# Graph attention with slots of two octs: the slot tiles split by partition, the weight matrix block-diagonal, five whole products for the sums

### What is the reference?

```python
x = x + conv_block(layernorm(x), edges)            # graph attention, then a GELU MLP
x = x + ffn(layernorm(x))                          # shared MLP + 2 of 4 experts

# graph attention, 8 heads of C = 32
q, k, v = [(x @ W.T + b).reshape(n, 8, 32) for W, b in ...]
e = (edge_attr @ We.T).reshape(-1, 8, 32)
alpha = sum(q[dst] * (k[src] + e), axis=-1) / sqrt(C)
ex = exp(alpha - segment_max(alpha, dst)[dst])
alpha = ex / (segment_sum(ex, dst)[dst] + 1e-16)
out = segment_sum((v[src] + e) * alpha[..., None], dst)
```

### Which lines change?

An oct no longer takes two and a half tiles. Each of the five tiles of a slot holds 64 edges of the first oct in partitions 0 to 63 and 64 of the second in 64 to 127: edge 5p + t of an oct stands in partition p of tile t. Its five indices then lie side by side in a row of 20 bytes, and no tile is joined from two loads. The scores stand in columns 0 to 319 for both octs; the moving operands pick them with a stride. The transposed weights are copied to the diagonal blocks of a zeroed `PT`, in four copies in place of one, and one product over all 128 edges and 128 rows sums both octs. The same change also reorders the first stage: statistics in seven parts with the root taken by GpSimd, smaller loads first, the slot bounds worked out in between, the first indices loaded before the stage ends. The first rows and weights of the last stage are loaded at the end of the attention stage.

```diff
-                            s, done = srci[j % GB], idx_landed[j % GB]
-                            sp.dma_start(s[:, 0:KB], src_t[bass.ds(oa, KB * P)].rearrange("(t p) -> p t", p=P)).then_inc(done, 16)
-                            sp.dma_start(s[:, KB:2 * KB], src_d[bass.ds(ob, KB * P)].rearrange("(t p) -> p t", p=P)).then_inc(done, 16)
+                s, done = srci[j % GB], idx_landed[j % GB]
+                sp.dma_start(s[0:HP, :], a["src"][bass.ds(oa, OW)].rearrange("(p t) -> p t", t=T)).then_inc(done, 16)
+                sp.dma_start(s[HP:P, :], a["src"][bass.ds(ob, OW)].rearrange("(p t) -> p t", t=T)).then_inc(done, 16)
...
-                        def join_indices(j, value):
-
-                            dve.wait_ge(idx_landed[j], value)
-                            dve.tensor_copy(srcg[j][0:HP, :], srci[j][0:HP, KB - 1:KB]).then_inc(idx_ready, 1)
-                            dve.tensor_copy(srcg[j][HP:P, :], srci[j][HP:P, KB:KB + 1]).then_inc(idx_ready, 1)
...
-                            ch.step(dve.tensor_reduce(nmx[:, j:j + 1], pS[:, 0:SW], AX.X, ALU.max, negate=True))
+                            ch.step(dve.tensor_reduce(nmx[:, j:j + 1], pS[:, 0:OW], AX.X, ALU.max, negate=True))
...
-                            dve.tensor_copy(PT[:, :, :], pPT[:, 0:SW].rearrange("p (t r) -> p t r", r=P)).then_inc(pt_emptied, 1)
+                            for o in range(2):
+                                rows = slice(o * HP, (o + 1) * HP)
+                                for odd in range(2):
+                                    n = (T + 1 - odd) // 2
+                                    dve.tensor_copy(PT[rows, odd:T:2, rows],
+                                                    pPT[odd * HP:(odd + 1) * HP, 0:n * P].rearrange("p (t r) -> p t r", r=P)[:, :, rows]).then_inc(pt_emptied, 1)
...
-                                    pe.matmul(pS[r:r + C, o * HP:o * HP + OW], qh[half][:, c, g + o, :],
-                                              FT[j % 2][:, c, o * OW:(o + 1) * OW], start=True, stop=False)
+                                    pe.matmul(pS[r:r + C, 0:OW].rearrange("p (t n) -> p t n", n=HP), qh[half][:, c, g + o, :],
+                                              FT[j % 2][:, c, :].rearrange("p (t n) -> p t n", n=P)[:, :, o * HP:(o + 1) * HP], start=True, stop=False)
                             for o in range(2):
-                                m = pe.matmul(pS[o * HP:(o + 1) * HP, o * HP:o * HP + OW],
+                                m = pe.matmul(pS[o * HP:(o + 1) * HP, 0:OW].rearrange("p (t n) -> p t n", n=HP),
                                               G3[half][0:K3, g + o, :, :].rearrange("p c r -> p (c r)"),
-                                              F3[s][0:K3, o * OW:(o + 1) * OW], start=False, stop=True)
+                                              F3[s][0:K3, o * OW:(o + 1) * OW].rearrange("k (n t) -> k t n", t=T), start=False, stop=True)
...
-                            for t in range(KB):
-                                m = pe.transpose(pPT[:, t * P:(t + 1) * P], Pw[j % 2][:, t * P:(t + 1) * P], ident[:, :])
+                            for i, (t0, t1) in enumerate(PAIRS):
+                                m = pe.transpose(pPT[0:(t1 - t0) * HP, i * P:(i + 1) * P], Pw[j % 2][:, t0 * HP:t1 * HP], ident[:, :])
...
-                            for o in range(2):
-                                rows = slice(o * HP, (o + 1) * HP)
-                                m = pe.matmul(pZ[rows, 0:ZW], PT[:, t, rows], F[s][:, o * TO + t, D:FP], start=(t == 0), stop=(t == KB - 1))
+                            m = pe.matmul(pZ[:, 0:ZW], PT[:, t, :], F[s][:, t, D:FP], start=(t == 0), stop=(t == T - 1))
...
-                                m = pe.transpose(pM[:, t * DE:(t + 1) * DE], F3[s][0:DE, t * P:(t + 1) * P], ident[0:DE, 0:DE])
+                                m = pe.transpose(pM[:, t * DE:(t + 1) * DE], F3[s][0:DE, t:CH:T], ident[0:DE, 0:DE])
...
-                                    for t in range(KB):
+                                    for t in range(T):
                                         z = z_part(j, t)
```

In the first stage the order of the loads, of the statistics and of the indices changes:

```diff
+                        load_x(0)
                         sp.dma_start(bk_d.rearrange("(d o) -> d o", o=1), a["W3"][:, DE:DE + 1]).then_inc(bk_stored, 16)
...
-                        sp.dma_start(src_d[HP:], a["src"]).then_inc(src_stored, 16)
-                        sp.dma_start(src_d[0:HP], a["src"][0:HP]).then_inc(src_stored, 16)
+                        sp.dma_start(firsts[:, :], a["dst_first"].partition_broadcast(P)).then_inc(first_landed, 16)
+                        for i in range(2, N7):
+                            load_x(i)
...
+                            if i == I_INDEX:
+                                sp.wait_ge(offs_ready, 1)
+                                at = starts(0, 2 * AHEAD)
+                                for j in range(AHEAD):
+                                    load_indices(sp, at[2 * j], at[2 * j + 1], j)
...
+                            pool.tensor_tensor(rstd[:, m], var[:, m], half1[:, :], ALU.pow).then_inc(rstd_done, 1)
...
+                        look(0)
+                        moments(0)
                         normalize(0)
...
+                        load_first(sp)
```

More of the change, by code:

```diff
@@ L77, in build @@
     OW = CH // 2
-    TO = T // 2
     HP = P // 2
-    SW = OW + HP
-    KB = SW // P
     HR = P // C
-    assert T == 5 and KB * P == SW and DE == HP
+    assert OW == HP * T and DE == HP
     KV = 2 * D
@@ L131, in build, with load_first @@
         consts_ready = sem("consts_ready")
+        W = 4
+        cuts = [0, 3] if NB > 5 else [0]
+        while NB - cuts[-1] > 0:
+            cuts.append(min(cuts[-1] + W, NB))
+        parts = list(zip(cuts[:-1], cuts[1:]))
+        NS = len(parts)
+        wd = [t1 - t0 for t0, t1 in parts]
+        assert max(wd) <= W
+        xn0 = sbt(top, "xnb0", [P, W, D])
+        WskT = sbt(top, "WskT", [P, KD, D])
+        rows = sbt(top, "rows", [P, 3 * D + NE])
+        wbt = sbt(top, "wbt", [P, 3, D])
+        ws_landed = sem("ws_landed")
+        xn_landed = [sem(f"xn_landed3{i}") for i in range(2)]
+        def load_first(sp):
+            first = [
+                (WskT[:, :, :], a["WskipT"].rearrange("(k p) c -> p k c", p=P)),
+                (rows[:, 0:D], a["bskip"].partition_broadcast(P)),
+                (rows[:, D:2 * D], a["b2"].partition_broadcast(P)),
+                (rows[:, 2 * D:3 * D], a["sb3"].partition_broadcast(P)),
+                (rows[:, 3 * D:3 * D + NE], a["gb"].partition_broadcast(P)),
+                (wbt[:, :, :], a["Wbeta"].rearrange("(k d) -> k d", k=3).partition_broadcast(P)),
+            ]
+            assert len(first) == NW3S - 4
+            for dst, src in first:
+                sp.dma_start(dst, src).then_inc(ws_landed, 16)
+            t0, t1 = parts[0]
+            sp.dma_start(xn0[:, 0:t1 - t0, :], xn_v[:, t0:t1, :]).then_inc(xn_landed[0], 16)
         mid = ExitStack()
@@ L141, in build, with load_indices, starts @@
             sel_ready = sem("sel_ready")
+            srci = [sbt(mid, f"srci{i}", [P, T], I32) for i in range(GB)]
+            idx_landed = [sem(f"idx_landed{i}") for i in range(GB)]
+            f3_landed = [sem(f"f3_landed{i}") for i in range(SLOTS)]
+            offs_ready = sem("offs_ready")
+            IDX, F3N, AHEAD, GA = 32, 64, 8, 6
+            def load_indices(sp, oa, ob, j):
+                s, done = srci[j % GB], idx_landed[j % GB]
+                sp.dma_start(s[0:HP, :], a["src"][bass.ds(oa, OW)].rearrange("(p t) -> p t", t=T)).then_inc(done, 16)
+                sp.dma_start(s[HP:P, :], a["src"][bass.ds(ob, OW)].rearrange("(p t) -> p t", t=T)).then_inc(done, 16)
+            def starts(first, n):
+                _, at = nc.values_load_multi_w_load_instructions(
+                    offs[0:1, bass.ds(first, n)], engines=[mybir.EngineType.SP], min_val=0, max_val=E,
+                    skip_runtime_bounds_check_because="clamped to E by the vector engine")
+                return at
             with ExitStack() as s1:
@@ L193, in build @@
                 WKT = 2
+                I_COUNT, I_BOUNDS, I_INDEX = 1, 3, 4
+                assert N7 >= 6 and W7 == 7
                 with nc.Block() as block:
@@ L197, in _, with load_x @@
                     def _(sp):
-                        sp.dma_start(firsts[:, :], a["dst_first"].partition_broadcast(P)).then_inc(first_landed, 16)
-                        for i in range(N7):
+                        def load_x(i):
                             sp.dma_start(U[:, i * W7:(i + 1) * W7, 0:D], x_d[:, i * W7:(i + 1) * W7, :]).then_inc(x_landed[i], 16)
+                        load_x(0)
                         sp.dma_start(bk_d.rearrange("(d o) -> d o", o=1), a["W3"][:, DE:DE + 1]).then_inc(bk_stored, 16)
@@ L241, in _ @@
                                 sp.wait_ge(q_stored[i], 16 * (n + (i == 0)))
-                                sp.wait_ge(kv_stored[i], 16 * n)
```

(141 more changed lines are left out.)

78 lines of the change are left out of this document (24 added, 54 removed).

### What does the profiler show before the change?

How to read it: one execution, slowest core, us unless ns; L and a number is a source line. 1 busy time by engine, 2 the same in 40 slices (tenths; PEclk the granted TensorE clock), 3 DMA queues, 4 the chain that set the end, 5 groups by cost and what they waited for, 6 DMA issues and landing times. The chain is left out here.

```text
span 3569.7 us, 74106 instructions
## 1 busy us (share of the span) xinstructions
PE 3324.2 (93%) x21766; PEld 1953.2 (55%) x21766; DVE 1893.8 (53%) x5189; ACT 1756.5 (49%) x5019; POOL 1987.5 (56%) x2143
## 2 busy tenths in 40 slices
PE   5969999999999999999999999999995899999998
PEld 2435555555555555555555555555553556565565
DVE  6334444444444444444444444444444677777764
ACT  2235555555555555555555555555552332332322
POOL 3067777777777777777777777777773000000000
PEclk9989999999999999999999999999997999999998
DMA  6578888888888888888888888888886000000000
GB/s 187 191 215 245 242 244 244 242 243 243 241 243 242 244 243 243 243 242 245 243 243 242 243 244 243 243 242 243 241 234 181 18 29 23 25 24 24 21 18 18
DMA packets 645948, 671.50 MB, mean 188 GB/s; under 512 B 409748, under 2 KB 509822, under 8 KB 645872
## 3 DMA queue, kind: packets, MB, share of 16 engines
q0 software_dynamic: 159424, 522.25, 45.9%
q1 hardware_dynamic: 486464, 148.51, 19.5%
HBM read 638.25 MB, written 33.05 MB: 188 GB/s over the span
## 5 line engine op out<-in xcount | busy, mean ns | idle before, releaser
L602 POOL DMA_INDIRECT F<-kv_rows,srci x1592 | 1532.7, 963 | 530.2 <-issue 458.9
L876 PE MATMUL pZ<-F,PT 128*64 128x320 f32 x4704 | 757.2, 441 | 0.0
L849 PE MATMUL ring<-ident,F 128*128 128x128 f32 x3954 | 663.1, 283 | 95.5 <-DMA F<-kv_rows,srci 93.3
L849 PEld LDWEIGHTS ring<-ident,F 128*128 128x128 f32 x3954 | 440.8, 142 | 340.1 <-issue 236.9
L770 ACT ACTIVATE FT<-ring 128x512 f32<-128x512 f32 (+1 forms) x1186 | 578.0, 524 | 71.8 <-PE ring L849 68.4
L797 ACT ACTIVATE Zs<-pZ 32x128 f32<-32x128 f32 x1568 | 420.1, 268 | 362.9 <-PE pZ L876 334.1
L671 DVE COPY PT<-pPT 128x384 f32<-128x384 f32 x393 | 219.0, 557 | 677.2 <-PE pPT L869 652.3
L776 ACT ACTIVATE Pw<-pS,nMn 128x384 f32<-128x384 f32 x394 | 228.7, 580 | 592.6 <-DVE nMn L666 571.2
L876 PEld LDWEIGHTS pZ<-F,PT 128*64 128x64 f32 x4704 | 348.4, 136 | 230.5 <-issue 41.4
L1198 POOL TENSOR_TENSOR rs<-vr,half 128x4 f32<-128x4 f32 (+2 forms) x39 | 37.9, 972 | 766.4 <-DVEq L1234 766.4
L602 POOL DMA_INDIRECT F<-kv_rows,srcg x398 | 377.0, 947 | 121.2 <-issue 120.9
(11 more groups left out here) (204 smaller groups left out, 3870.6 us busy)
## 6 DMA issues: line engine op xcount, KB each, us to landing
F<-in_edge_attrT SPq DMA_DIRECT2D x792, 80.0 KB
F<-kv_rows,srci POOLq DMA_INDIRECT x1592
F<-in_dst SPq DMA_DIRECT2D x792, 20.0 KB
srci<-src_front SPq DMA_DIRECT2D x800, 1.5 KB
kv_rows<-kvs SPq DMA_DIRECT2D x7, 1792.0 KB, 6.4
qb<-q_cols SPq DMA_DIRECT2D x100, 64.0 KB
F<-kv_rows,srcg POOLq DMA_INDIRECT x398
U<-in_x SPq DMA_DIRECT2D x7, 896.0 KB, 10.9
```

The lines of the kernel that those rows point to most:

```text
L602: pool.indirect_dma_start(out=F[s][:, t, 0:KV], out_offset=None, in_=kv_d, in_offset=bass.IndirectOffsetOnAxis(ap=idx, axis=0),).then_inc( ...
L849: m = pe.transpose(ring[n % 2][:, k * w + (t - t0) * P:k * w + (t - t0 + 1) * P], F[j][:, t, k * P:(k + 1) * P], ident[:, :])
L876: m = pe.matmul(pZ[rows, 0:ZW], PT[:, t, rows], F[s][:, o * TO + t, D:FP], start=(t == 0), stop=(t == KB - 1))
```

### How fast was the old version?

| | before |
|---|---|
| median of 3 runs | 3575.26 us (3572.85 to 3576.65) |
| the profiled execution, its own time | 3571.46 us |
| its span | 3569.7 us |
| TensorE busy in the span | 3324.2 us (93%) |
| VectorE, ScalarE, GpSimd busy | 1893.8, 1756.5, 1987.5 us |
| attention stage, 235 to 2700 us: TensorE, GpSimd busy | 2365.38, 1870.90 us of 2465 |
| DMA share in that stretch | 0.85 |

### Did it help?

Slower: a run takes 15.4% more time than it did.

| | before | after |
|---|---|---|
| median | 3575.02 us (8 runs, 3571.98 to 3576.65) | 4124.59 us (8 runs, 4119.64 to 4126.75) |
| ratio, 95% interval | | 1.1537 (1.1525 to 1.155) |
| span of the profiled execution | 3569.7 us | 4126.8 us |
| TensorE busy, 235 to 2700 us | 2365.38 of 2465 us | 2465.00 of 2465 us |
| DMA share in that stretch | 0.85 | 0.69 |

The change costs 549.6 us, 1.40 us for each of 392 slots. First the timeline of TensorE in the kernel after, one slot: start us, us covered, what ran. The answering lines of before are the earlier trace rows.

What follows compares the result with a forecast made beforehand. The prediction took TensorE, nearly always busy over 392 attention slots, to set the end: 3575 + 365 - 85 - 52 = 3803 us, given as 3800 us with a range of 3735 to 3880 us.

Steps and rivals of the forecast that it cites:

- the scores keep their count and columns: Attention stage on TensorE: the scores' products stay the same in count and columns; no time was added for them.
- could add more: Remark on the scores' operand read at distances of 20 bytes: it might add time beyond the sum; no size given.
- The sums, +365 us: Weighted sums on TensorE: ten whole-product records take 2.7 us in place of 1.77, about 0.93 us more a slot.
- The waits for gathers, -85 us: TensorE in the attention stage: a longer slot gives gathers time, so their 93.3 us of waits nearly vanish.
- The ends of the stages, -52 us: Starts of the first, attention and last stages: earlier or smaller loads and split statistics save about 25, 12 and 15 us.
- The copies and joins on VectorE: Four copies behind the weights' transposes and the two joins that go are on VectorE, which has slack; no time added.

### Why was the prediction wrong?

It had the direction, 3800 us with a range up to 3880 us, and the measured 4124.59 us lies 245 us above that range.

**The main cause of the measured slowdown** is TensorE's time per slot, in two parts. The weighted sums went from six half products, which run side by side in pairs, to five whole ones, which can't: three passes of about 0.55 us became five, 1.77 us to 2.78 us a slot. With only three of the five whole products the kernel took 3703.19 us, 421.4 us less than with five. And with the kernel before's six half products merely written in another order, three of one oct ahead of three of the other, so that fewer of them could pair, its slot grew by 0.59 us and it took 3657.70 us in place of 3577.66. The second part: the new places of the edges make TensorE read the edge features one element in five. With neighbouring elements read in the scores alone the kernel took 3895.68 us, 228.9 us less, and with it in the transposes as well 3786.92 us, a further 108.8 us.

**The step that failed: "the scores keep their count and columns".** The prediction took from this that they keep their time, and put the 20-byte distance into a remark without a size ("could add more"). Count and columns did stay, but the record of the scores' edge-feature product went from 460 to 756 ns. For the transposes of the edge features, whose weights are loaded at the same distance, the prediction had no term at all; that load went from 138 to 209 ns. Together the two cost 337.7 us, and the whole miss is 325 us. The other three terms were off too, by some +34, -75 and +25 us as worked out below, and nearly cancel; that is luck.

The Trainium skill, "SBUF — State Buffer", section "Door 1: The DMA port swizzle", states that SBUF has lines of 16 bytes and that each access which crosses to a new line pays a penalty. At 20 bytes every element lies on another line; the two runs that read neighbouring elements agree with a penalty for that, 0.69 against 1.27 us for the scores' product and 138 against 209 ns for the load. They don't tell at which distance it begins.

**The sums, +365 us: right in mechanism, somewhat small.** The forecast was 0.93 us for every slot. In a quiet slot that is what came: in the run that read neighbouring elements in both places such a slot is 6.45 us long (1506.48 to 1512.93) against 5.52 us. Part of it is luck, as the group itself grew by 1.01 us and the stretch from the last transposes to it shrank by 0.09 us. But in two of eight slots, 98 in all, one record of the sums had also run beside the product of queries and edge weights, and there the two groups grew by 1.28 us (2.62 to 3.90 us, the same in the run without strides). That makes 0.93 times 294 and 1.28 times 98, about 399 us.

**The waits for gathers, -85 us: right in mechanism, too small.** The listed waits fell by 85.5 us, as forecast, and TensorE's idle time between 235 and 2700 us fell from 99.6 us to nothing. But the terms leave over more: about 399 for the sums and 337.7 for the strides less 27 for the ends of the stages (below) give 710 us, and 549.6 us were measured, so about 160 us went with the waits. The run that only reordered the half products says nearly the same by itself: 0.59 us more in each of 392 slots is 231 us, the kernel took 80.0 us more, and 151 us went. The step that was wrong is taking a wait for its listed idle time: in one slot a wait listed with 0.26 us made the way from the transposes of the weights to the scores 0.47 us longer, as the overlap of neighbours is lost around it and a profile counts that as busy.

**The ends of the stages, -52 us: too large.** The first sum starts at 212.5 us where it started at 229.5 us, 17 us earlier, and after the last slot's sums (their last weight load starts at 2706.3 and 3273.6 us) the kernel takes 853.2 in place of 863.4 us, 10 us less: 27 us in all. The waits that were named did shrink, 30.6 to 13.7 us and 23.2 to 9.6 us at the front. Part of it was given back: waits of 8.2 us in all for VectorE's copies in the first stage are new, and behind the longer one, of 5.37 us, the four records of keys and values took 3.78 us where they took 1.88 us ahead of it. TensorE waited from 124.4 to 129.7 us, and its granted clock from 127 to 134 us is 0.51, about the lower of TensorE's two levels, 1.2 and 2.4 GHz. The first 183 us of the kernel before had a mean clock of 1.00, those of the changed kernel 0.95; over the whole first stage, up to the first sum, it is 0.93 and 0.90.

**The copies and joins on VectorE: right.** The one copy of 557 ns became four, 1.38 us in a slot, and TensorE had no idle time before the sums. The packets of the hardware queue went from 486,464 to 230,416 and its share from 19.5% to 13.4% of the span. Over the span that is 143 us less, but the queue of the gathers went from 45.9% to 43.3% of the longer span, 148 us more. So the DMA share of the attention stage fell, 0.85 to 0.69, because the stage grew: times its length from the first slot's sums to the last slot's, 2476 us and 3059 us, it is about 2.1 ms in both.

### What carries over to other kernels?

Before changing where elements lie, follow each new access pattern to every engine that reads it. A layout that makes one small load cheaper (here the indices) can put a stride into operands that the busiest engine reads; price it per record, not by counts and columns, and look at operands loaded as weights too.

Judge small products by passes over the array, not by their number: compare the time that a group covers with its records times their pace. Where two groups of output rows run side by side, merging them into a block-diagonal product with more tiles adds passes. Waits that vanish pay only little where the engine on the critical path is hardly ever idle, but they can pay more than the profile lists: here some 150 us for 99.6 us of idle time.

### What was not expected of the hardware?

- A moving f32 operand of 320 columns, read at a distance of 20 bytes, made each record 756 ns in place of 458 ns. The group of two products with 64 output rows each went from 0.69 to 1.27 us. An operand read as five runs of 64 neighbours cost nothing: 445 ns for a record, as for 320 in one piece.
- A load of 128 columns of f32 weights in 64 partitions at the same distance took 209 ns in place of 138 ns.
- Products start out of the order in which they are written in the kernel; whether the engine or a step ahead of it changes the order isn't shown. With three products of one column half written ahead of three of the other, the six took 2.35 us, four product times; in the trace the fourth of the twelve records starts at 1506.19 us, with the third, and 0.60 us after the first. Starts in the written order would allow one pair, at the change of oct, and need at least five product times, 2.7 us. The kernel before shows it too: one record of the sums starts at 1516.76 us, and the last record of the product written ahead of them at 1516.97 us. The Trainium skill, "TensorE: Matmul & The Clock Gate", section "The mechanism" of its part 3, states that TensorE pulls weight loads ahead of products in flight where they go to another row group or to the background weight buffer, and that products themselves start and end strictly in order. The trace agrees on the loads: in the stretch from 1505.78 to 1505.98 us a load runs for 0.07 us while products cover all 0.20 us. The order of the products' starts, by the numbers above, doesn't agree; the measurement decides.
- A wait cost the engine more than its listed time. Waits that left TensorE idle for 99.6 us in the attention stage gave back some 150 us when they vanished.
